# History rows gathered from a copy of the video table that ends in 128 spare last rows

## The chip, the cores and the metric

The kernel runs on one core of a Trainium2 chip. The metric is the device time of one execution in microseconds (us). Three runs of the kernel before gave 1263.64, 1257.6 and 1264.13 us, median 1263.64 us. The engines are TensorE (PE; its weight loads PEld), ScalarE (ACT), VectorE (DVE), GpSimd (POOL) and SyncE (SP); "POOLq" or "SPq" is the same engine issuing DMA.

## What is computed

A recommender scores 512 users. For each user 200 history ids pick rows of 64 float32 (256 bytes) of the video table `item_emb[0]`, which has V = 12500 rows (3.2 MB). A three-layer network scores each row against the user's target video, a masked softmax makes weights of the scores, and the weighted rows are summed. Author and tag tables are only averaged (done with one-hot counts). All that and 18 gathered categories then pass a cross network and a dense network.

```python
hist_emb = item_emb[0][hist_ids]                       # 512 x 200 rows of 64
attn_in = concatenate([q, hist_emb, q - hist_emb, q * hist_emb], -1)
score = mlp3(attn_in, A1, a1, A2, a2, A3, a3)[..., 0]
w = softmax(where(hist_mask <= 0, -1e9, score)) * maskf
hist_att = (w / max(w.sum(-1), 1e-6))[..., None] * hist_emb   # summed over the 200
```

The ids matter here. A negative id counts from the end of the table, and an id above 12499 reads the last row, 12499. Of the 200 history positions, 24 are drawn below 12500 or so, and the other 176 are drawn up to about 100000, so that 0.88 x 0.875 = 77% of all history ids end at row 12499. The category ids are drawn in the same way: user column 4 and item columns 4, 5 and 6 stay inside their tables, and of every other column some 87% are beyond the end and read one and the same last row.

## The kernel before

The 512 users are two halves of 256, handled side by side on the two halves of the partitions. NBLK = 16 blocks hold PB = 16 users of each half, 3200 tokens per half, that is CH = 25 columns of 128 tokens. For each block GpSimd issues 50 indirect DMAs (25 columns, 2 halves) of 128 rows each into the one buffer `emb`, 800 in all (helper `gather`, L387). Their indices come from `istage` (two buffers), which VectorE copies from `hidx`, a table of all ids that was clamped to 0..V-1 and transposed at the start. In the function `gather_block` GpSimd waits for `staged`, and for every four columns until TensorE has transposed the same columns of the block before (`emb_t`, transposes at L487), because `emb` is single. ScalarE moves the transposes to `embT` (L784).

TensorE then works through eight steps of two users a block: layer 1 (L499), layer 2 (L536), layer 3 (L545), one-hot counts of authors and tags (L511), the spread of the softmax weights (L559). ScalarE does each relu (L792, L809) and the count copies (L802), VectorE the weights `wq` (L1035), one-hots (L1044) and the softmax. In every second block, from block 2, step 0 also has a pooled product of 98 matmuls (L521, 8.09 us); these eight products serve as marks in the trace below.

Block 0 is written out, and during it the author and tag tables are loaded in 14 slices of 448 KB (SP, L333) into three slots of `embT`; a slot must be freed by VectorE (L1019) before SP issues the next slice, and ScalarE splits each slice into parts (L761, L766). Blocks 1 to 14 are loops of two blocks a turn on TensorE (one loop of four turns, one of three), ScalarE (seven turns) and VectorE; block 15 is written out. GpSimd's loop covers blocks 1 to 14 too, in seven turns. The loop of SP moves scores (`Sc<-srow`, L352) and loads masks. Instructions themselves come over the same 16 DMA engines, through the queues that the profile calls "instruction" (q8, pages of 16 KB, and q14, pages of 8 KB).

After the last history gather GpSimd issues a load of D1 (L415) and 68 gathers of categories from `cat_x`; SP loads the late weights after the last pooled product. The dense tail follows.

Of the kernel before, what the change touches and what calls it, by code (L numbers as in the profile page):

```python
# [24 lines left out]
ALU = mybir.AluOpType  # L25
ACT = mybir.ActivationFunctionType
AX_X = mybir.AxisListType.X
F32 = mybir.dt.float32
# [5 lines left out]
P = 128  # L34


def recommender(nc, user_cat, user_num, ctx_cat, ctx_num, hist_ids, author_ids, tag_ids, hist_mask,
# [44 lines left out]
    with ExitStack() as ctx:  # L82
        def sb(name, shape, dt=F32):
            return ctx.enter_context(nc.sbuf_tensor(name, shape, dt))
# [23 lines left out]
        istage = sb("istage", [P, 2, 2, CH], U32)  # L108
        qT = sb("qT", [P, HALF])
# [103 lines left out]
        hidx_ok = sem("hidx_ok")  # L213
        setT = sem("setT")
# [70 lines left out]
        SOFT = 15  # L285

# [8 lines left out]
        def _(sp):  # L295
# [25 lines left out]
            sp.wait_ge(ld_ids, 48)  # L321
            def load_slices(n0, n1):
                for n in range(n0, n1):
                    dst = slot[n % 3]
# [48 lines left out]
        def _(pool):  # L373
            pool.memset(ident[:, :], 0.0).then_inc(consts, 1)
            pool.memset(sel[0:32, :, :], 0.0).then_inc(consts, 1)
            pool.iota(iota_i, pattern=[[1, P]], base=0, channel_multiplier=0).then_inc(consts, 1)
            pool.wait_ge(consts, 3)
# [19 lines left out]
            def gather_block(b, u, first):  # L397
                pool.wait_ge(staged, b + 1)
                pool.sem_inc(turns, 1)
                for c in range(CH):  # L400
                    if not first and c % 4 == 0:
                        pool.wait_ge(emb_t, TG * (b - 1) + c // 4 + 1)
                        pool.sem_inc(turns, 1)
                    for h in range(2):
                        gather(emb[:, c, E * h:E * h + E], item_emb[0], istage[:, u, h, c:c + 1], got[c])

            gather_block(0, 0, True)
            with pool.Fori(1, NBLK - 1, 2) as b:
                gather_block(b, 1, False)
                gather_block(b + 1, 0, False)  # L410
            gather_block(NBLK - 1, 1, False)

# [498 lines left out]
        def _(dve):  # L911
# [13 lines left out]
            def clamp(f, i, w, signal=None):  # L925
# [3 lines left out]
                last = v.tensor_scalar(f, w, 0.0, float(V - 1), ALU.max, ALU.min)  # L929
# [3 lines left out]
            clamp(hid_f, hid_i, hid_w, hid_ok)  # L933
# [20 lines left out]
            for b in range(2):  # L954
                v.tensor_scalar(istage[:, b, :, :], hidx[:, :, CH * b:CH * b + CH], 1.0, None, ALU.mult).then_inc(staged, 1)
# [48 lines left out]
            assert n_set[0] == N_SET  # L1004
            dve.wait_ge(consts, 3)
# [101 lines left out]
            def stage(b, u):  # L1107
# [4 lines left out]
                v.tensor_scalar(istage[:, u, :, :], src, 1.0, None, ALU.mult).then_inc(staged, 1)  # L1112
# [178 lines left out]
```

## Time and profile before

| | |
|---|---|
| median of three runs | 1263.64 us |
| the profiled execution | 1263.63 us, span 1261.8 us |
| PE busy | 1072.6 us (85%) |
| POOL busy | 852.9 us (68%) |
| ACT busy | 755.3 us (60%) |
| DVE busy | 620.8 us (49%) |
| software DMA queue q0 (the gathers) | 28240 packets, 29.94 MB, 72.2% of the 16 engines' span |
| mean granted TensorE clock | 0.933 of full |

Busy time is summed over an engine's instructions; waits, register work and branches are not in it. The chain of waits follows back from the last instruction what released each step; "issue" in it is time in which an engine waited for nothing that the profile shows. The granted clock is a share of 2.4 GHz.

### The profile page before, as it was taken

The page shows a single profiled execution, that of the slowest core. Times are in us where ns is not written, and L with a number is a line of the kernel's source. Part 1 is how long each engine was busy: PE and PEld are TensorE (multiplying, and loading weights), DVE is VectorE, ACT ScalarE, POOL GpSimd, SP SyncE. Part 2 cuts the span into 40 slices and gives each one's busy share as a digit, 9 for nine tenths or more (in the row PEclk, how much of TensorE's full clock was granted, in tenths as well). Part 3 has the DMA queues.
Part 4 walks back from the last instruction along what each step waited for, and adds up shares of the span by engine and source line. Part 5 has one row for each costly group of instructions (what it writes and reads, how often), then busy time and mean ns, then how long its engine had stood idle before and what let it go on. Part 6 is the DMA issues. An engine that isn't in the chain of part 4 may idle for free.

```text
span 1261.8 us, 24474 instructions
## 1 busy us (share of the span) xinstructions
PE 1072.6 (85%) x7362; PEld 720.9 (57%) x7362; DVE 620.8 (49%) x1748; ACT 755.3 (60%) x1812; POOL 852.9 (68%) x882
## 2 busy tenths in 40 slices
PE   2456899982999679993999779995999799999998
PEld 1333567651676446762676446764676467666644
DVE  6433665550646436461646446462646364557420
ACT  3465777661767557672767557673767475677411
POOL 6777777773777747773777747775777677777710
PEclk9976899996999879996999889997999899999999
DMA  8888578887698858886688848886889888884420
GB/s 134 51 68 81 51 27 27 26 26 24 26 27 27 27 23 26 26 27 23 26 27 28 26 23 26 27 27 27 28 26 28 28 26 26 27 55 49 87 44 1
DMA packets 52027, 44.48 MB, mean 35 GB/s; under 512 B 18945, under 2 KB 36578, under 8 KB 51874
## 3 DMA queue, kind: packets, MB, share of 16 engines
q0 software_dynamic: 28240, 29.94, 72.2%
q1 hardware_dynamic: 21562, 12.57, 3.5%
q8 instruction: 75, 1.23, 0.4%
q14 instruction: 78, 0.64, 0.2%
q10 hardware_dynamic: 2072, 0.10, 0.1%
HBM read 42.14 MB, written 0.00 MB: 33 GB/s over the span
## 4 chain that ended last, share of the span: by engine, by line
PE 76%; issue 10%; DMA 7%; ACT 3%; DVE 2%; POOL 1%; SPq 0%; ACTq 0%; DVEq 0%; POOLq 0%
PE ps L536 28%; PE ps L499 15%; PE ps L511 13%; PE ps L521 5%; PE ps L545 5%; PE ps L487 4%; PE ps L664 2%; DMA embT<-in_L_rec_item_emb 2%; PE ps L559 2%; DMA Sc<-srow 2%; DMA parts<-in_L_rec_Wh 1%; POOL emb L387 1%; DMA emb<-in_L_rec_item_emb,istage 1%; ACT idT L773 1%; PE ps L715 1%
## 5 line engine op out<-in xcount | busy, mean ns | idle before, releaser
L387 POOL DMA_INDIRECT emb<-in_L_rec_item_emb,istage x800 | 778.9, 974 | 325.3 <-issue 236.1
L536 PE MATMUL ps<-h,A2s 128*128 128x400 f32 x1024 | 420.7, 535 | 35.0 <-ACT h L809 30.7
L792 ACT ACTIVATE h<-ps,qbias 128x200 f32<-128x200 f32 x1024 | 353.7, 433 | 149.0 <-PE ps L499 125.6
L1044 DVE TENSOR_TENSOR oh_lo<-ps,idT 100x1024 bf16<-100x1024 bf16 x242 | 166.9, 690 | 263.8 <-PE ps L511 263.4
L499 PE MATMUL ps<-embT,wq 64*128 64x200 f32 x2048 | 223.3, 355 | 54.3 <-issue 53.0
L536 PEld LDWEIGHTS ps<-h,A2s 128*128 128x128 f32 x1024 | 185.1, 201 | 138.2 <-issue 33.5
L511 PE MATMUL ps<-oh_hi,oh_lo 100*128 100x98 bf16 x2048 | 223.4, 290 | 27.5 <-issue 14.7
L511 PEld LDWEIGHTS ps<-oh_hi,oh_lo 100*128 100x128 bf16 x2048 | 184.4, 132 | 107.5 <-issue 93.6
L809 ACT ACTIVATE h<-ps,vecT 128x400 f32<-128x400 f32 x256 | 153.4, 599 | 137.4 <-PE ps L536 90.9
L499 PEld LDWEIGHTS ps<-embT,wq 64*128 64x128 f32 x2048 | 179.4, 195 | 93.9 <-issue 75.3
L802 ACT ACTIVATE cnt<-ps 128x392 bf16<-128x392 f32 x256 | 129.2, 505 | 61.0 <-PE ps L511 53.3
L1035 DVE SCALAR_TENSOR_TENSOR wq<-A1p,qT,ps 128x256 f32<-128x256 f32 x242 | 109.9, 477 | 104.7 <-PE ps L499 95.4
L1044 DVE TENSOR_TENSOR oh_hi<-ps,idT 100x784 bf16<-100x784 bf16 x242 | 134.3, 555 | 0.0
L1098 DVE CUSTOM_DVE_ANT_0 junk<-ps,embT 128x200 bf16<-128x200 f32 x256 | 83.1, 362 | 73.2 <-PE ps L559 73.2
L545 PE MATMUL ps<-h,A3s 128*32 128x400 f32 x512 | 59.4, 537 | 25.7 <-ACT h L809 25.2
L487 PE MATMUL ps<-ident,emb 128*128 128x128 f32 x400 | 71.8, 297 | 8.8 <-DMA emb<-in_L_rec_item_emb,istage 6.4
L487 PEld LDWEIGHTS ps<-ident,emb 128*128 128x128 f32 x400 | 47.8, 153 | 54.4 <-issue 40.1
L521 PEld LDWEIGHTS ps<-parts,cnt 128*128 128x128 bf16 x784 | 64.9, 98 | 3.1 <-ACT cnt L802 2.6
L784 ACT ACTIVATE embT<-ps 128x512 f32<-128x512 f32 (+1 forms) x112 | 61.6, 550 | 8.1 <-PE ps L487 8.1
L521 PE MATMUL ps<-parts,cnt 128*128 128x192 bf16 x784 | 66.0, 246 | 0.0
L820 ACT ACTIVATE srow<-ps,a3c 128x400 f32<-128x400 f32 x64 | 38.0, 594 | 39.2 <-PE ps L545 35.2
L664 PE MATMUL ps<-cnt,parts 128*128 128x512 f32 x104 | 47.0, 596 | 1.2 <-ACT cnt L899 1.2
(152 smaller groups left out, 497.7 us busy)
## 6 DMA issues: line engine op xcount, KB each, us to landing
emb<-in_L_rec_item_emb,istage POOLq DMA_INDIRECT x800, 8.5
embT<-in_L_rec_item_emb SPq DMA_DIRECT2D x12, 448.0 KB, 7.3
Sc<-srow SPq DMA_DIRECT2D x128, 3.1 KB
parts<-in_L_rec_D SPq DMA_DIRECT2D x1, 2048.0 KB, 11.3
parts<-in_L_rec_D POOLq DMA_DIRECT2D x1, 1280.0 KB, 20.1
embT<-in_L_rec_item_emb SPq DMA_DIRECT2D x2, 384.0 KB
parts<-in_L_rec_A SPq DMA_DIRECT2D x2, 256.0 KB, 4.9
mrow<-in_r_hist_mask SPq DMA_DIRECT2D x32, 12.5 KB
```

What stands on the lines that cost most here:

```text
L387: pool.indirect_dma_start(out=dst, out_offset=None, in_=table, in_offset=bass.IndirectOffsetOnAxis(ap=idx, axis=0)).then_inc(done, 16)
L487: i = nc.tensor.transpose(ps[:, BTR, P * n:P * n + P], emb[:, c, :], ident[:, :])
L499: i = mm(ps[:, BZ1 + 2 * (j % 2) + h, L * m:L * m + L], wq[E * h:E * h + E, j % 2, P * m:P * m + P], embT[E * h:E * h + E, u, L * j:L * j ...
L511: i = mm(ps[:, BCN, v:VS * NHI:VS], oh_lo[0:LH, j % 2, 2 * v + h, :], oh_hi[0:LH, j % 2, 2 * v + h, :], start=(h == 0), stop=(h == 1))
L521: i = mm(ps[:, bank, 0:3 * E], cnt[:, hi, :], parts[t][:, hi, :], start=(hi == 0), stop=(hi == NHI - 1))
L536: i = mm(z2, A2s[:, c, :], h1[:, j % 2, c, :], start=(c == 0), stop=(c == HK - 1))
L545: i = mm(ps[32 * n:32 * n + 32, BSC, 0:2 * L], A3s[:, :], h2[:, n, :], start=True, stop=True, tile_position=(0, 32 * n))
L792: i = nc.scalar.activation(h1[:, j % 2, m, L * h:L * h + L], ps[:, BZ1 + 2 * (j % 2) + h, L * m:L * m + L], ACT.Relu, bias=bias)
L802: nc.scalar.activation(cnt[:, :, v0:v0 + VS], ps[:, BCN, 0:VS * NHI].rearrange("p (h v) -> p h v", v=VS), ACT.Copy).then_inc(cn_mv, 1)
L809: nc.scalar.activation(h2[:, j % 4, :], ps[:, BZ2, 0:2 * L], ACT.Relu, bias=vecT[:, R_A2:R_A2 + 1]).then_inc(h2_ok, 1)
L1035: v.scalar_tensor_tensor(out=wq[:, j % 2, :], in0=A1p[:, :], scalar=q, in1=kA1 if const else A1hd[:, :], op0=ALU.mult, op1=ALU.add).then_i ...
L1044: i = v.tensor_tensor(oh[0:LH, j % 2, :, :].rearrange("l v (m d) -> l v m d", d=2), (kiota if const else iota)[0:LH, comp, 0:n].rearrange( ...
```

## The change

A DRAM tensor `spare` of V + 128 rows is added. While SP loads the table slices it also issues eight DRAM-to-DRAM copies of 1536 rows (393 KB) each of the video table, ahead of slices 4 to 11, and ahead of slice 3 one of the last 212 rows and one that writes the last row 128 times behind the table. GpSimd's blocks 0 and 1 are written out and still gather from the table itself; then GpSimd waits once for all ten copies, and its loop covers blocks 2 to 15 in seven turns and gathers from `spare`. The ids are no longer clamped at the top when `hidx` is made; instead VectorE's staging takes the smaller of the id and a bound: V-1 for blocks 0 and 1, and V-1+p in partition p for the others (`cap`). So an id beyond the table reads, in each of the 128 partitions, a row of its own, all with the same contents. The staging is the same number of instructions as before. GpSimd has one `iota` more, VectorE one small copy more. The loops of TensorE, ScalarE and VectorE and the number of gathers stay as they are.

```diff
+        cap_i = sb("cap_i", [P, 1], I32)
+        cap = sb("cap", [P, 1])
+        spare = nc.dram_tensor("spare", [V + P, E], F32).ap()
...
+        NCOPY = 8
+        CROWS = V // (NCOPY * P) * P
+        COPY0 = 3
...
+            def copy_rows(n):
+                r = slice(CROWS * n, CROWS * (n + 1))
+                sp.dma_start(spare[r, :].rearrange("(p b) e -> p (b e)", p=P),
+                             item_emb[0, r, :].rearrange("(p b) e -> p (b e)", p=P)).then_inc(copied, 16)
+
+            def copy_rest():
+                r = slice(CROWS * NCOPY, V)
+                sp.dma_start(spare[r, :], item_emb[0, r, :]).then_inc(copied, 16)
+                sp.dma_start(spare[V:V + P, :], item_emb[0, V - 1:V, :].to_broadcast([P, E])).then_inc(copied, 16)
+
             def load_slices(n0, n1):
                 for n in range(n0, n1):
+                    if COPY0 < n <= COPY0 + NCOPY:
+                        copy_rows(n - COPY0 - 1)
+                    if n == COPY0:
+                        copy_rest()
...
+            pool.iota(cap_i[:, :], pattern=[[0, 1]], base=V - 1, channel_multiplier=1).then_inc(cap_ok, 1)
...
-            def gather_block(b, u, first):
+            def gather_block(b, u, first, table):
...
-                        gather(emb[:, c, E * h:E * h + E], item_emb[0], istage[:, u, h, c:c + 1], got[c])
-
-            gather_block(0, 0, True)
-            with pool.Fori(1, NBLK - 1, 2) as b:
-                gather_block(b, 1, False)
-                gather_block(b + 1, 0, False)
-            gather_block(NBLK - 1, 1, False)
-
+                        gather(emb[:, c, E * h:E * h + E], table, istage[:, u, h, c:c + 1], got[c])
+
+            gather_block(0, 0, True, item_emb[0])
+            gather_block(1, 1, False, item_emb[0])
+            pool.wait_ge(copied, 16 * (NCOPY + 2))
+            with pool.Fori(2, NBLK, 2) as b:
+                gather_block(b, 0, False, spare)
+                gather_block(b + 1, 1, False, spare)
...
-            clamp(hid_f, hid_i, hid_w, hid_ok)
+            clamp(hid_f, hid_i, hid_w, hid_ok, float(1 << 24))
...
-                v.tensor_scalar(istage[:, b, :, :], hidx[:, :, CH * b:CH * b + CH], 1.0, None, ALU.mult).then_inc(staged, 1)
+                v.tensor_scalar(istage[:, b, :, :], hidx[:, :, CH * b:CH * b + CH], float(V - 1), None, ALU.min).then_inc(staged, 1)
...
+            dve.wait_ge(cap_ok, 1)
+            v.tensor_copy(cap[:, :], cap_i[:, :])
...
-                v.tensor_scalar(istage[:, u, :, :], src, 1.0, None, ALU.mult).then_inc(staged, 1)
+                v.tensor_scalar(istage[:, u, :, :], src, cap[:, 0:1], None, ALU.min).then_inc(staged, 1)
```

## Rows read from the trace of the kernel before

**Rows 1.** The page, chain that ended last, shares of the span by engine.

```profile
PE 76%; issue 10%; DMA 7%; ACT 3%; DVE 2%; POOL 1%; SPq 0%; ACTq 0%; DVEq 0%; POOLq 0%
```

**Rows 2.** Chain in order of time (start us, us, what): pooled products and issue pieces.

```profile
216.46 8.09 PE ps L521 x98
...
268.89 1.55 PE ps L499 x16
...
282.56 13.67 issue
...
301.86 10.26 issue
...
926.22 8.09 PE ps L521 x98
...
986.01 9.42 issue
...
1056.17 8.09 PE ps L521 x98
...
1178.45 8.09 PE ps L521 x98
```

**Rows 3.** Timeline of ACT and PE (start, us, engine, line, operation [idle before <-releaser]).

```profile
722.49 1.38 ACT L792 ACTIVATE h<-ps,qbias 128x200 f32<-128x200 f32 x4 [9.65 <-issue]
733.50 0.59 ACT L809 ACTIVATE h<-ps,vecT 128x400 f32<-128x400 f32 x1 [9.24 <-issue]
...
576.97 3.15 PE L499 MATMUL ps<-embT,wq 64*128 64x200 f32 x16 [7.46 <-issue]
860.80 3.15 PE L499 MATMUL ps<-embT,wq 64*128 64x200 f32 x16 [10.83 <-issue]
```

**Rows 4.** DMA share in tenths, 40 slices: 712 to 752 us, then 300 to 320 us.

```profile
DMA  9987997789968977967852000001013333253368
...
DMA  7779788939679989334320000000000000123122
```

**Rows 5.** Stages (us, busy of PE PEld DVE ACT POOL, PEclk, DMA share, GB/s).

```profile
164.00:282.00 118.00, 113.48 (x838) 78.48 (x836) 66.45 (x194) 82.38 (x209) 89.36 (x95) 0.99 0.88 27
1168.00:1182.00 14.00, 13.99 (x110) 10.59 (x111) 6.76 (x29) 8.45 (x21) 10.65 (x12) 1.00 0.16 30
```

**Rows 6.** DMA issues: the page's, then those of 1168 to 1182 us; us to landing.

```profile
emb<-in_L_rec_item_emb,istage POOLq DMA_INDIRECT x800, 8.5
embT<-in_L_rec_item_emb SPq DMA_DIRECT2D x12, 448.0 KB, 7.3
...
parts<-in_L_rec_item_emb,cat_x POOLq DMA_INDIRECT x12, 2.4
```

**Rows 7.** Timeline of POOL: two gathers of block 1, the first of block 2.

```profile
158.80 0.94 POOL L387 DMA_INDIRECT emb<-in_L_rec_item_emb,istage  x1 [0.30 <-issue]
160.05 0.94 POOL L387 DMA_INDIRECT emb<-in_L_rec_item_emb,istage  x1 [0.30 <-issue]
...
163.79 0.94 POOL L387 DMA_INDIRECT emb<-in_L_rec_item_emb,istage  x1 [0.30 <-PE ps L487]
```

**Rows 8.** Groups by line: busy us, mean ns of one | idle us before, releasers.

```profile
L387 POOL DMA_INDIRECT emb<-in_L_rec_item_emb,istage x800 | 778.9, 974 | 325.3 <-issue 236.1 <-PE ps L487 86.5 <-DVE istage L1112 2.7
```

**Rows 9.** Timeline of SP and ACT in block 0: slices, and ACT waiting for them.

```profile
99.94 0.37 SPq L333 DMA_DIRECT2D embT<-in_L_rec_item_emb  x1
...
103.03 28.15 SPq L333 DMA_DIRECT2D embT<-in_L_rec_item_emb  x4
...
107.15 0.95 ACT L761 ACTIVATE parts<-embT 128x896 bf16<-128x896 f32 x1 [5.42 <-DMA embT<-in_L_rec_item_emb]
114.24 0.94 ACT L761 ACTIVATE parts<-embT 128x896 bf16<-128x896 f32 x1
```

**Rows 10.** Timeline of POOL: the D1 load and the last category gather.

```profile
1119.99 0.93 POOL L415 DMA_DIRECT2D parts<-in_L_rec_D  x1
...
1205.06 0.94 POOL L387 DMA_INDIRECT parts<-in_L_rec_ctx_emb,cat_x  x1 [0.30 <-issue]
```

More of the change, by code:

```diff
@@ L213, in recommender @@
         hidx_ok = sem("hidx_ok")
+        cap_ok = sem("cap_ok")
+        copied = sem("copied")
         setT = sem("setT")
@@ L923, in _, with clamp @@
             chain(v.memset(nums[:, :, 18:19], 1.0))
-            def clamp(f, i, w, signal=None):
+            def clamp(f, i, w, signal=None, top=float(V - 1)):
                 chain(v.tensor_scalar(w, i, 0.0, float(V), ALU.is_lt, ALU.mult))
                 chain(v.tensor_tensor(w, i, w, ALU.add))
-                last = v.tensor_scalar(f, w, 0.0, float(V - 1), ALU.max, ALU.min)
+                last = v.tensor_scalar(f, w, 0.0, top, ALU.max, ALU.min)
                 chain(last) if signal is None else last.then_inc(signal, 1)
             dve.wait_ge(ld_hid, 16)
-            clamp(hid_f, hid_i, hid_w, hid_ok)
+            clamp(hid_f, hid_i, hid_w, hid_ok, float(1 << 24))
             dve.wait_ge(ld_cat, 48)
```

## The prediction

> **What bounds the kernel now.** I read the shares of the chain of waits first. TensorE holds three quarters of it, and the second entry is not an engine's work but "issue", 10% of the span, over 120 us [rows 1]. The chain in order of time shows where that is: two pieces of some 10 us in each turn of the loops, at the point where an odd block begins [rows 2]. The reader is to see that they come once per taken branch. I take the eight pooled products as marks. From the first to the last are 1178.45 - 216.46 = 961.99 us, seven intervals of two blocks. The last interval, which holds the loops' end and so no jump back on TensorE or ScalarE, is 1178.45 - 1056.17 = 122.28 us. Seven of those are 855.96 us, so 106.0 us are lost in six intervals, 17.7 us each; the smallest loss is that of the sixth, 1056.17 - 926.22 - 122.28 = 7.67 us [rows 2].
>
> Who waits there, the timeline tells: at 712 us ScalarE stands still for 9.65 us, does five instructions in 1.9 us and stands again for 9.24 us; TensorE at its own jumps stands 7.46 to 13.67 us [rows 2, 3]. No semaphore is named, and instructions come over the DMA engines, so I read this as waiting for code.
>
> The last view says what this waiting hangs on. In the stretch from 712 us one slice is 1 us. The DMA engines are 0.7 to 0.9 busy until slice 20, and empty from slice 22, that is at 734 us, because GpSimd has no free buffer and issues nothing; ScalarE starts again at 733.50 us [rows 3, 4]. The same holds at 301.86 us, where the second standstill of 10.26 us ends at 312.12 us; in slices of 0.5 us from 300 us the engines run empty at slice 21, at 310.5 us [rows 2, 4]. So a page of code seems to stand behind all the gathers that are under way.
>
> And those are slow. In the middle of the loops 95 gathers in 118 us keep the engines 0.88 busy, 1.09 us of all engines per gather, against one gather every 160.05 - 158.80 = 1.25 us: nearly saturated [rows 5, 7]. Twelve category gathers of the same form (128 rows of 256 bytes), of columns whose ids nearly all lie inside the tables, take 0.16 x 14 / 12 = 0.19 us each and land after 2.4 us instead of 8.5 us [rows 5, 6]. What differs is that 77% of the history ids read one row.
>
> The next bound behind this is GpSimd itself: 100 gathers x 1.25 us are 125 us for two blocks, against 122.28 us that TensorE needs [rows 2, 7]. It waits for TensorE for 86.5 us in all, mostly while TensorE stands [rows 8].
>
> **The change part by part.** The sum is made against the profiled execution, 1263.63 us (1.8 us outside the span), which is the median of the runs shown.
>
> Spread rows: in blocks 2 to 15 each of 128 partitions has its own last row. I take the price of the twelve quiet gathers, 0.19 us. The bounds are 0.19 us and today's 1.09 us. The 700 gathers then leave the engines some 15% busy, and landing falls from 8.5 to 2.4 us, 6.1 us less. TensorE hardly waits for a gather in the loops, so this alone gives nothing; what it frees is the code. TensorE's first standstill at the four jumps shown is 13.67, 7.46, 10.83 and 9.42 us, mean 10.3 us [rows 2, 3]; less 6.1 us of queue leaves 4.2 us. ScalarE's two standstills run beside and partly behind it, each 9 us before, some 3 us after; the second can peep out a little, while VectorE's lead of two users hides some. I take 4.5 us lost per jump, between 2 us and the 7.67 us that the cheapest jump costs already today. Six jumps: 27 us instead of 106.0 us, so 79 us are won. A slow stretch of TensorE is in this: the 16 matmuls behind a jump take 3.15 us, against 1.55 us elsewhere [rows 2, 3], and a shorter standstill can only shorten that.
>
> What is late next is GpSimd. By my numbers two blocks take 122.3 + 4.5 = 126.8 us on TensorE and 125 us on GpSimd. So TensorE stays the slower by a hair, and the gathers keep their lead. GpSimd's own floor for the whole kernel: block 2 begins at 163.79 us, 700 gathers x 1.25 us end at 1039 us, D1 and the 68 gathers take the 86 us from 1119.99 to 1205.06 and its end, and 56 us of tail come behind: 1181 us [rows 7, 10]. It is just below the forecast. Unless part of the tail moves ahead of the last gathers, it also caps the gain.
>
> The copies: 3.2 MB read and written by SP's queue, in block 0. Such a DRAM-to-DRAM copy is not in the trace. The nearest row is a slice of 448 KB, which lands after 7.3 us between hot gathers [rows 6]; a copy of 393 KB I put at 7.3 us, between 2 us and 15 us, as it also writes to DRAM. What it delays is the slices queued behind it. Those for which ScalarE waits are the even ones, such as slice 8, issued at 99.94 us and used at 107.15 us after 5.42 us of waiting; the copy before each was issued many us earlier, together with the slice before. The odd slices have the copy right ahead, but have slack: slice 9 is issued at 103.03 us and is used without waiting at 114.24 us, 11.2 us later [rows 9]. A copy of 4 us ahead of 7.3 us just fills that. I take 3 us for all of it, between 0 and 8 x 3 = 24 us. The SP queue also carries the first score moves; they are read only a block later.
>
> The new wait: behind `copied` on GpSimd stand all gathers of blocks 2 to 15, and behind them TensorE. Copy 8 is issued ahead of slice 11, about 117 us, and should land by 125 us or, at 15 us, by 132 us; the first gather behind it goes out at 163.79 us today [rows 7]. Over 30 us of slack, so nothing.
>
> The rest: the `iota` and the small copy lie in the start, the staging is one instruction as before, off every path, and GpSimd's loop makes seven turns as before. Zero, with a bound of 1 us to either side.
>
> Sum: 1263.6 - 79 + 3 = 1187.6, say **1188 us**. Its own range is 1170 (2 us a jump, no delay of the slices) to 1208 us (7.67 us a jump).
>
> The Trainium skill (DMA: Bandwidth & Descriptors, "Queues, rings and completion order") says that a DMA engine serves its queues in turn and changes after each packet, some 9 to 17 descriptors. By that a page of code would wait about a microsecond for a gather packet, not for the backlog, and nothing would be won: 1267 us. The stretch from 712 us speaks against it here [rows 3, 4]; it is the third rival.
>
> The same page ("Latency and other measured facts") tells of DMA copies with power-of-two row pitches that ran at 103 GB/s, at 214 after padding by 4 KiB, and at 97 after padding by 192 B: small shifts need not spread anything. The spare rows lie just 256 B apart. At 103 GB/s a gather's 32 KB would take an estimated 0.32 us; no run here shows it yet.
>
> **The rivals.** First, the spare rows stay half hot, since 128 neighbours fill only 32 KB while the twelve quiet gathers spread over whole tables. Nothing in the trace shows neighbours. With half the queue left (landing 5.4 us), a jump costs midway between 4.5 and 17.7 us, 11 us: 66 us lost instead of 27, and 1188 + 39 = 1227 us.
>
> Second, GpSimd becomes the bound. Its gathers average 974 ns over the span, not 940 [rows 8], when VectorE or a jump of its own holds it up: 100 x (0.97 + 0.30) = 127 us, plus a jump of 1 to 2 us, 128.5 us for two blocks. Seven times 1.7 us more than mine: 1200 us. For it speaks how near the two are, against it that GpSimd starts with a lead.
>
> Third, no relief: fetching code takes 10 us however empty the engines are, or the repeated row is not what makes gathers slow. Then 1263.6 + 3 = 1267 us. Against it stand the twelve gathers and the two standstills that end with the backlog.
>
> Fourth, slower than before: the copies land late and GpSimd's new wait holds block 2. From the wait's end T GpSimd needs 875 + 86 + 56 = 1017 us, so it costs as much as the jumps give back from about T = 247 us on; at 265 us the kernel takes 1282 us. For it speaks only that no such copy is in the trace; the copies would have to take eight times what I bound them at.
>
> **How the numbers follow.** Forecast 0.61 (1188), half hot 0.12 (1227), GpSimd 0.11 (1200), no relief 0.12 (1267), late copies 0.04 (1282). Half a per cent, 6.3 us, is about what a measurement of this kernel tells from no change; so faster 0.84, same 0.11 (most of the third), slower 0.05. The range is 1167 to 1238 us: below lies the case that the dense tail moves ahead of GpSimd's last gathers, above no relief and late copies.
>
> **What would show it.** Right, if q0's share falls from 72% to below 25% and gathers of blocks 2 to 15 land in under 3.5 us, "issue" in the chain falls from 10% to 4% or less, and the intervals between pooled products are 125 to 129 us, all alike. The first rival shows in a DMA share of 0.4 to 0.7; the second in TensorE waiting for the gathers and GpSimd never for TensorE; the third in a cool q0 with pieces of 10 us still there; the fourth in a gap of GpSimd ahead of block 2. Later slices would show as longer waits of ScalarE in block 0. I am wrong if the first pooled product moves from 216.46 us by over 10 us, or if the time leaves the range.

## The result: 6.5% faster, and the profile after

The changed kernel takes 1179.9 us (1179.33 to 1182.79), the kernel before 1263.53 us on the same chip: ratio 0.9353, interval 0.9321 to 0.9384. The forecast was 1188 us, with a range of 1167 to 1238 us. The profiled spans are 1261.8 and 1178.4 us, 83.4 us apart, and the rows below are of those two executions.

The page of the changed kernel, its span, the DMA line of the 40 slices, the gathers' queue, the chain's shares by engine, one group by line, and the DMA issues (the last number is the time to landing):

```profile
span 1178.4 us, 24486 instructions
...
DMA  8989842111111111111111111111111111115640
...
q0 software_dynamic: 28240, 29.94, 21.5%
...
PE 63%; POOL 18%; issue 7%; DMA 7%; ACT 3%; DVE 2%; SPq 1%; POOLq 0%; ACTq 0%; DVEq 0%
...
L410 POOL DMA_INDIRECT emb<-spare,istage x700 | 661.8, 945 | 213.3 <-issue 209.7
...
emb<-spare,istage POOLq DMA_INDIRECT x700, 2.4
embT<-in_L_rec_item_emb SPq DMA_DIRECT2D x12, 448.0 KB, 10.4
spare<-in_L_rec_item_emb SPq DMA_DIRECT2D x8, 384.0 KB, 17.5
...
emb<-in_L_rec_item_emb,istage POOLq DMA_INDIRECT x100, 14.0
```

The same 28240 packets and 29.94 MB of q0 now take 21.5% of the engines' span instead of 72.2%. The 700 gathers from the copy land after 2.4 us, where 8.5 us was the middle of all 800 before [rows 6]. In the line of tenths the cut is sharp: 8 and 9 through the first slices, in which blocks 0 and 1 still gather from the table, then 1 until the late weights are loaded. "Issue" has gone from 10% to 7% of the chain and POOL from 1% to 18% [rows 1].

The chain in order of time (start, us, what): the standstills at four of TensorE's jumps, one of ScalarE's (at 669.52 us, where TensorE passes from its first loop to its second), and one step at the end.

```profile
306.80 2.07 issue
...
426.81 2.34 issue
...
547.14 2.44 issue
...
669.52 1.68 issue
...
788.07 2.75 issue
...
1109.23 7.19 DMA parts<-in_L_rec_item_emb,cat_x
```

The standstills of 7.5 to 13.7 us [rows 2, 3] are now 1.7 to 2.8 us. The second piece of each turn, ScalarE's, is out of the chain.

The pooled products as marks, from TensorE's timeline: the first, the seventh and the eighth.

```profile
246.85 8.25 PE L544 MATMUL ps<-parts,cnt 128*128 128x192 bf16 x98
...
970.85 8.25 PE L544 MATMUL ps<-parts,cnt 128*128 128x192 bf16 x98
...
1087.00 8.25 PE L544 MATMUL ps<-parts,cnt 128*128 128x192 bf16 x98
```

| part of the span, us | before | after | difference | forecast |
|---|---|---|---|---|
| start to the first product | 216.46 | 246.85 | +30.4 | +3 |
| seven intervals | 961.99 | 840.15 | -121.8 | -79 |
| last product to the end | 83.35 | 91.4 | +8.0 | 0 |
| span | 1261.8 | 1178.4 | -83.4 | -76 |

(The marks before are read from the chain, those after from the timeline, which puts a product 0.17 us earlier.) So the sum came within 8 us of its goal, with three terms that were off: the loops gave 43 us more than forecast, the start and the tail took back 35 us more.

**The loops.** The last interval, which has no jump, is the measure for the others. Its row of windows (us, busy of PE PEld DVE ACT POOL, PEclk, DMA share, GB/s), of the kernel before and of the changed one; under each the same view of 260 to 960 us:

```profile
1056.17:1178.45 122.28, 118.29 (x871) 80.94 (x869) 69.21 (x208) 85.39 (x213) 92.07 (x98) 0.99 0.72 40
...
260.00:960.00 700.00, 606.99 (x4387) 418.95 (x4386) 345.15 (x996) 430.99 (x1082) 472.03 (x500) 0.92 0.80 26
```

```profile
970.85:1087.00 116.15, 115.98 (x870) 80.16 (x869) 68.71 (x208) 85.39 (x213) 88.12 (x94) 1.00 0.24 39
...
260.00:960.00 700.00, 685.47 (x5097) 471.69 (x5094) 408.80 (x1180) 509.11 (x1277) 529.35 (x561) 1.00 0.14 29
```

ScalarE is busy for 85.39 us in both last intervals: the same work. TensorE needs 118.29 and 115.98 us. But before, it also stood still for 3.99 us; after, for 0.17 us. Where it stood, its timeline before shows (two of three places):

```profile
1098.92 1.76 PE L499 MATMUL ps<-embT,wq 64*128 64x200 f32 x13 [2.03 <-issue]
...
1117.24 0.35 PE L559 MATMUL ps<-wpart,sel 96*128 96x200 bf16 x2 [1.39 <-issue]
```

These are no jumps back: the first lies inside block 14, in the last turn of the loop, the second where the loop has ended and block 15 begins, and no semaphore is named. So the interval that I took as free of the queue had 122.28 - 116.15 = 6.13 us of it.

The other intervals did not hold the same 6.13 us. The stretch from a product to the jump behind it, before, and the same stretch after:

```profile
369.58:429.35 59.77, 59.66 (x471) 42.46 (x469) 33.19 (x97) 41.37 (x104) 43.63 (x48) 1.00 0.88 27
```

```profile
367.02:426.81 59.79, 59.67 (x472) 42.47 (x469) 33.06 (x97) 41.38 (x104) 45.27 (x48) 1.00 0.14 29
```

It takes 59.8 us whether the DMA share is 0.88 or 0.14, and in intervals two to six it took 59.77 to 60.15 us before. Only in the first interval was it longer, 282.56 - 216.46 = 66.10 us [rows 2], and there the chain before runs over two score moves:

```profile
227.26 11.08 DMA Sc<-srow
...
244.30 13.93 DMA Sc<-srow
```

All else that the queue cost in these six intervals lies at the jump and behind it. Here are the six before and after, from the first product to the seventh:

```profile
216.46:1056.17 839.71, 732.74 (x5307) 505.26 (x5305) 418.64 (x1206) 521.72 (x1308) 574.17 (x608) 0.93 0.82 26
```

```profile
246.85:970.85 724.00, 709.47 (x5306) 490.49 (x5305) 418.53 (x1206) 521.87 (x1308) 547.56 (x580) 1.00 0.14 29
```

Against the quiet interval of 116.15 us the six lost 839.71 - 6 x 116.15 = 142.8 us before, and lose 27.1 us after. So 115.7 us are won in them, and 6.1 us in the last. TensorE stood still for 107.0 us and now does for 14.5 us; the rest, 23.3 us, is shorter busy time at a higher clock. The granted clock of the 700 us stretch went from 0.92 to 1.00 with the long standstills gone; the 16 matmuls behind the jump at 306.80 us take 1.74 us, where they took 3.15 us [rows 3]. That is part of the gain at the jumps.

**The start.** ScalarE's waits for the table slices, from the waits of each kernel (total us, times, longest), before and after:

```profile
ACT parts L761 <- DMA embT<-in_L_rec_item_emb: 22.2, 5, 8.1
```

```profile
ACT parts L784 <- DMA embT<-in_L_rec_item_emb: 50.8, 6, 18.2
```

That is 28.6 us more, nearly the 30.4 us by which the first product moved. The timeline of SP, ACT and POOL after shows the copies as they are issued, the longest of these waits, and GpSimd's first gather of block 2:

```profile
94.69 5.34 SPq L332 DMA_DIRECT2D spare<-in_L_rec_item_emb  x1
...
132.68 6.79 SPq L332 DMA_DIRECT2D spare<-in_L_rec_item_emb  x1
137.69 0.95 ACT L784 ACTIVATE parts<-embT 128x896 bf16<-128x896 f32 x1 [18.21 <-DMA embT<-in_L_rec_item_emb]
...
189.35 0.94 POOL L410 DMA_INDIRECT emb<-spare,istage  x1 [0.30 <-issue]
```

A copy lands after 17.5 us, above even my bound of 15 us. SP is held at the instruction itself for 3.5 to 6.8 us at five of the ten copies (some 0.6 us at the others), and the slice behind it is issued that much later and lands after 10.4 us instead of 7.3 us. GpSimd's new wait for the copies costs nothing: block 2's first gather goes out 0.30 us after the one before it. But that is 25.6 us later than before, at 189.35 us instead of 163.79 us [rows 7].

**The end.** From 189.35 us on GpSimd issues its gathers without a pause. It was idle for 213.3 us ahead of the 700 of them, and 700 x 0.30 = 210 us of that is the step that lies between any two. They end 875 us later, at 1064 us. That makes 125 us for two blocks, while TensorE needs 724.00 / 6 = 120.7 us: GpSimd is the slower of the two. TensorE never waits for a gather in the loops, because the gathers started with a lead, but that lead is used up at the end. The chain leaves TensorE in block 12 and follows GpSimd from there, and behind the last product TensorE waits for GpSimd's categories:

```profile
858.54 0.60 PE ps L510 x4
...
859.38 0.94 POOL emb L410
```

```profile
1116.55 1.09 PE L676 MATMUL ps<-ident,parts 128*128 128x128 f32 x4 [5.00 <-DMA parts<-in_L_rec_item_emb,cat_x]
```

The two engines end nearly level. In the repeat of this kernel on another chip the chain stays on TensorE (80%) and has GpSimd at 6% and "issue" at 3%.

### The profile page after: what moved, and what is told of

Its sections match the earlier page's. It is cut to its first block, busy times and chain, and to the rows that moved or that the text cites. A ratio compares the mean times of both kernels' runs of the same rounds, so it can differ in the third digit from the quotient of the medians.

```text
span 1178.4 us, 24486 instructions
## 1 busy us (share of the span) xinstructions
PE 1048.2 (89%) x7362; PEld 706.0 (60%) x7362; DVE 621.0 (53%) x1749; ACT 755.8 (64%) x1812; POOL 846.1 (72%) x883
## 3 DMA queue, kind: packets, MB, share of 16 engines
q0 software_dynamic: 28240, 29.94, 21.5%
## 4 chain that ended last, share of the span: by engine, by line
PE 63%; POOL 18%; issue 7%; DMA 7%; ACT 3%; DVE 2%; SPq 1%; POOLq 0%; ACTq 0%; DVEq 0%
PE ps L559 23%; POOL emb L410 14%; PE ps L522 12%; PE ps L534 11%; DMA embT<-in_L_rec_item_emb 5%; PE ps L544 4%; PE ps L568 4%; PE ps L510 3%; PE ps L687 3%; POOL parts L410 3%; PE ps L582 2%; DMA emb<-in_L_rec_item_emb,istage 1%; ACT idT L796 1%; DMA parts<-in_L_rec_item_emb,cat_x 1%; PE ps L738 1%
## 5 line engine op out<-in xcount | busy, mean ns | idle before, releaser
L410 POOL DMA_INDIRECT emb<-spare,istage x700 | 661.8, 945 | 213.3 <-issue 209.7
L559 PE MATMUL ps<-h,A2s 128*128 128x400 f32 x1024 | 412.5, 526 | 57.5 <-ACT h L832 56.3
L559 PEld LDWEIGHTS ps<-h,A2s 128*128 128x128 f32 x1024 | 180.8, 197 | 157.3 <-ACT h L832 58.8
L522 PE MATMUL ps<-embT,wq 64*128 64x200 f32 x2048 | 216.4, 347 | 17.4 <-issue 12.0
L534 PEld LDWEIGHTS ps<-oh_hi,oh_lo 100*128 100x128 bf16 x2048 | 180.4, 130 | 79.5 <-issue 65.7
L534 PE MATMUL ps<-oh_hi,oh_lo 100*128 100x98 bf16 x2048 | 217.3, 285 | 1.9 <-ACT cnt L825 1.8
L522 PEld LDWEIGHTS ps<-embT,wq 64*128 64x128 f32 x2048 | 173.3, 189 | 56.0 <-issue 34.4
L410 POOL DMA_INDIRECT emb<-in_L_rec_item_emb,istage x100 | 110.3, 1103 | 63.2 <-PE ps L510 33.6
L568 PE MATMUL ps<-h,A3s 128*32 128x400 f32 x512 | 56.5, 513 | 0.5
## 6 DMA issues: line engine op xcount, KB each, us to landing
embT<-in_L_rec_item_emb SPq DMA_DIRECT2D x12, 448.0 KB, 10.4
spare<-in_L_rec_item_emb SPq DMA_DIRECT2D x8, 384.0 KB, 17.5
```

The costliest lines, as they stand in the source:

```text
L410: pool.indirect_dma_start(out=dst, out_offset=None, in_=table, in_offset=bass.IndirectOffsetOnAxis(ap=idx, axis=0)).then_inc(done, 16)
L522: i = mm(ps[:, BZ1 + 2 * (j % 2) + h, L * m:L * m + L], wq[E * h:E * h + E, j % 2, P * m:P * m + P], embT[E * h:E * h + E, u, L * j:L * j ...
L534: i = mm(ps[:, BCN, v:VS * NHI:VS], oh_lo[0:LH, j % 2, 2 * v + h, :], oh_hi[0:LH, j % 2, 2 * v + h, :], start=(h == 0), stop=(h == 1))
L559: i = mm(z2, A2s[:, c, :], h1[:, j % 2, c, :], start=(c == 0), stop=(c == HK - 1))
L568: i = mm(ps[32 * n:32 * n + 32, BSC, 0:2 * L], A3s[:, :], h2[:, n, :], start=True, stop=True, tile_position=(0, 32 * n))
```

## The experiments

They ran on other chips than the first pair. Every chip's ratio is to the kernel before on that chip, and products are marks as above. The edits are against the changed kernel.

**One last row.** All 128 partitions get the same bound again; copies, wait and loops stay.

```diff
-            pool.iota(cap_i[:, :], pattern=[[0, 1]], base=V - 1, channel_multiplier=1).then_inc(cap_ok, 1)
+            pool.iota(cap_i[:, :], pattern=[[0, 1]], base=V - 1, channel_multiplier=0).then_inc(cap_ok, 1)
```

> The changed kernel with all ids beyond the table reading the one row 12499 again, in the copy (the bound is V-1 in every partition); copies and the wait for them stay. Theory (the repeated row makes the gathers slow, and code waits behind them): the intervals between pooled products go back from 120.0 us to some 137 us, q0's share from 21.5% to over 70%, and block 0 stays as long as in the changed kernel (first product at 247 us), so the time is 1263.6 + 30 = about 1290 us, slower than before. Rival (gathering from another tensor, or later ids, makes the difference): it stays near 1180 us. Rival (the time of block 0 came from something else than the copies): about 1263 us.

Measured: 1243.37 us, ratio 1.0189 (1.0149 to 1.023). Its page, the queue and the landing, and its row of the loops:

```profile
q0 software_dynamic: 28240, 29.94, 70.5%
...
emb<-spare,istage POOLq DMA_INDIRECT x700, 8.0
...
260.00:960.00 700.00, 637.61 (x4660) 440.04 (x4658) 371.02 (x1071) 461.01 (x1157) 500.05 (x530) 0.96 0.83 27
```

The chain shows pieces of 10.25 and 8.89 us in one turn again. So the repeated row makes the gathers slow, wherever the table lies; the copy as such brings nothing and costs some 24 us (1243.37 against 1219.54 us for the kernel before). As a ratio the expectation held (1290 / 1263.6 = 1.021), as a time it did not, since the kernel before is faster on this chip; the intervals are 133.6 us instead of 137. The six intervals with jumps lose 99.6 us in all against its last one (117.04 us).

**Eight rows, two rows.** Partition p reads spare row p mod 8, and in a later run p mod 2.

```diff
-            v.tensor_copy(cap[:, :], cap_i[:, :])
+            chain(v.tensor_scalar(cap_i[:, :], cap_i[:, :], 7, None, ALU.bitwise_and))
+            v.tensor_scalar(cap[:, :], cap_i[:, :], float(V - 1), None, ALU.add)
```

(The iota starts at 0 for it; 1 stands in place of 7 for two rows.)

> The changed kernel with eight spare rows in use instead of 128 (the bound is V-1 plus p modulo 8). Theory A (what counts is how many reads meet one row, some 9 ns each: 1.09 us for about 98 repeated rows): 12 repeats a row are far below the 1.25 us spacing, the gathers stay quiet (q0 under 30%) and the time is near 1180 us. Theory B (all rows of a small neighbourhood are served one after another): a 2 KB neighbourhood is hot like one row, q0 over 60%, about 1290 us. Between them, a share in proportion to a memory page of a few KB would give 1200 to 1250 us.

> The changed kernel with two rows in use (the bound is V-1 plus p modulo 2), where eight were as good as 128. If reads of one row are served one after another and two rows side by side, a gather keeps the engines busy about half of the 1.09 us of one row, some 0.5 us, below the spacing of 1.25 us: no queue builds, q0 at 35 to 45%, landing 2.5 to 3.5 us, time within 10 us of the changed kernel on the same chip (1165 to 1190 us). If two neighbouring rows (512 bytes) are one place for the memory, it runs like the kernel with one row, 25 us above the kernel before.

Measured: eight rows 1175.03 us, 0.9639 (0.9584 to 0.9693), q0 20.2%, landing 2.4 us. Two rows 1172.75 us, 0.9718 (0.9646 to 0.9789), q0 21.6%, landing 2.6 us, where 35% to 45% was expected. The rows of the loops, first eight, then two:

```profile
260.00:960.00 700.00, 686.67 (x5113) 472.78 (x5112) 411.68 (x1192) 511.12 (x1282) 529.35 (x561) 1.00 0.13 29
```

```profile
260.00:960.00 700.00, 685.01 (x5093) 471.49 (x5092) 409.37 (x1183) 508.78 (x1276) 529.54 (x560) 1.00 0.15 29
```

The DMA share is 0.13 and 0.15 against 0.14 with 128 rows and 0.83 with one. A price per repeat of a row, under which two rows would keep half of it, is excluded. What it is about one single row stays open.

**No copies.** The copies and the wait are gone, and blocks 2 to 15 gather from the table itself with the bound V-1-p. The attention is then over wrong rows; the traffic is that of the changed kernel.

```diff
-                    if COPY0 < n <= COPY0 + NCOPY:
-                        copy_rows(n - COPY0 - 1)
-                    if n == COPY0:
-                        copy_rest()
...
-            pool.wait_ge(copied, 16 * (NCOPY + 2))
```

> The changed kernel without the ten copies and without the wait for them: blocks 2 to 15 gather from the video table itself, with the bound V-1-p in partition p, so that ids beyond it read 128 different rows whose contents are not the last row's (the attention part of the output is of the wrong rows). It isolates the price of the copies. Theory (the copies make block 0 longer): the first pooled product comes back from 247 us to about 217 us, the intervals stay at 120 us, and GpSimd's floor falls with the start: 1178.4 - 30 = 1148 us of span, about 1150 us. Rival (block 0 is longer for another reason, such as the later clamp of the ids or chance in the hot queue): it stays near 1180 us.

Measured: 1149.04 us, 0.9428 (0.9393 to 0.9463), 26 us less than eight rows on the same chip. The first product comes at 208.29 us, with one row 244.42 us and with eight 243.22 us: the copies delay it by 35 to 36 us, of which 26 reach the end. What reaches the end is the delay of block 2's first gather: it goes out at 162.04 us here and at 184.47 us with eight rows, and from it to the end are 984.1 and 985.6 us. GpSimd's shares of the chain here:

```profile
PE 48%; POOL 32%; issue 11%; DMA 3%; ACT 2%; DVE 2%; POOLq 0%; SPq 0%; DVEq 0%
```

**Copies early, copies behind slice 2.** Can another place make them cheap? In the first, all ten stand right behind the load of the first mask, ahead of the waits for vectors and ids; in the second all ten stand behind slice 2.

```diff
+            for n in range(NCOPY):
+                r = slice(CROWS * n, CROWS * (n + 1))
+                sp.dma_start(spare[r, :].rearrange("(p b) e -> p (b e)", p=P),
+                             item_emb[0, r, :].rearrange("(p b) e -> p (b e)", p=P)).then_inc(copied, 16)
...
             sp.wait_ge(ld_vec, 16 * N_VEC)
             sp.wait_ge(ld_ids, 48)
```

> The changed kernel with all ten copies issued by the SyncE queue right behind the first mask load (about 9 us), ahead of the first table slice, instead of between the slices; blocks 0 and 1 still gather from the table itself. Theory (it is the copies' place in the slices' queue, between hot gathers, that lengthens block 0 by 30 us; alone they are quick, 3.2 MB at about 180 GB/s or 18 us): slice 0 comes up to 15 us later, but the later slices are free; first pooled product at 222 to 235 us, time 1155 to 1168 us. Rival (the bytes cost their time wherever they stand): near 1180 us.

> The changed kernel with all ten copies in one go right behind slice 2 (about 16 us), ahead of slice 3, so that ScalarE's small loads and slices 0 to 2 go first; blocks 0 and 1 gather from the table. In the run with all copies at 9 us the vector loads and the first slices stood behind the copies, and the first product came at 260 us. Theory (the copies must neither stand ahead of the vector loads nor between the later slices): the first product comes at 225 to 235 us, time 1155 to 1165 us. Rival (a copy is slow beside hot gathers wherever it stands, and the slices wait for it): first product near 247 us, 1175 to 1185 us.

Measured: early 1187.74 us, 0.9727 (0.9681 to 0.9773), which is 1% slower than eight rows on the same chip; first product 259.65 us. Behind slice 2: 1180.79 us, 0.9767 (0.972 to 0.9813), against the changed kernel's 1174.02 us on that chip (0.972, 0.9674 to 0.9765); first product 251.24 us. The timeline of SP with early copies, and ScalarE's waits for slices there:

```profile
9.66 5.00 SPq L329 DMA_DIRECT2D spare<-in_L_rec_item_emb  x8
...
29.62 86.45 SPq L348 DMA_DIRECT2D embT<-in_L_rec_item_emb  x7
```

```profile
ACT parts L777 <- DMA embT<-in_L_rec_item_emb: 84.5, 8, 32.6
```

The early copies were issued in 5 us, and yet ScalarE's waits grew to 84.5 us, because the slices start at 29.62 us behind the wait for the vectors and then land after 15.3 us amid block 0's slow gathers. My theory, that only the order on SP's queue costs, failed, in both runs (expected were first products at 222 to 235 and 225 to 235 us). A backlog outlives the copies: the last of them landed by 40 us, but of what was issued from 60 to 100 us the slices landed after 20.1 us and the gathers after 18.8 us, against 7.2 and 7.1 us in that stretch of the kernel before (on the first chip). So extra traffic is dear in front of hot gathers as well as among them. What keeps the backlog up was not tested. The 18 us expected for the copies by themselves was assumed, not read from a row.

The changed kernel itself stood beside these runs, as the measure of that chip:

> The changed kernel itself, unchanged, beside the other three. On the chip of the second set of runs the kernel before took 1219.5 us instead of 1263.5. If what differs between chips is how fast the repeated row is served, the changed kernel, whose loops are quiet, should come out nearly alike on any chip (1165 to 1182 us, the rest being block 0), and the gain shrinks with the kernel before alone. If chips differ as a whole, its ratio stays 0.935 wherever it runs.

It took 1174.02 us there; its copies landed after 13.7 us and its slices after 11.0 us.

**All blocks from the copy.** If so, blocks 0 and 1 should be made quiet too. One DMA copies 97 rows per partition and two more the rest and the spare rows, right behind the category ids; GpSimd waits for them ahead of block 0, and the bound is made first.

```diff
-            gather_block(0, 0, True, item_emb[0])
-            gather_block(1, 1, False, item_emb[0])
             pool.wait_ge(copied, 16 * (NCOPY + 2))
+            gather_block(0, 0, True, spare)
+            gather_block(1, 1, False, spare)
...
-                v.tensor_scalar(istage[:, b, :, :], hidx[:, :, CH * b:CH * b + CH], float(V - 1), None, ALU.min).then_inc(staged, 1)
+                v.tensor_scalar(istage[:, b, :, :], hidx[:, :, CH * b:CH * b + CH], cap[:, 0:1], None, ALU.min).then_inc(staged, 1)
```

> All blocks, 0 and 1 too, gather from the copy with spread rows. The table is copied by one large DMA (97 rows or 24.8 KB a partition), one of the last 84 rows and one of the spare rows, issued right behind the category ids (about 4 us), and GpSimd waits for them ahead of block 0. Theory (block 0 is long because slices, copies and code stand behind hot gathers; without these both copies and slices are quick): GpSimd starts some 10 to 15 us later, but block 0 shrinks by more; first pooled product at 200 to 215 us, q0 about 13%, time 1130 to 1150 us. Rival (the copy costs its bytes and the vector loads queue behind it, as when all copies came early): GpSimd starts 20 us later and nothing is won, 1165 to 1190 us.

Measured: 1152.15 us (1151.25 to 1153.32), 0.9538 (0.9493 to 0.9583), which is 1.9% below the changed kernel's 1174.02 us on that chip, just above the range expected, and the fastest of the versions that do the whole computation. Its page (chain by engine, DMA issues) and GpSimd's first gather:

```profile
PE 50%; POOL 29%; issue 10%; ACT 4%; DMA 3%; DVE 2%; SPq 1%; POOLq 0%; ACTq 0%; DVEq 0%
...
emb<-spare,istage POOLq DMA_INDIRECT x800, 2.4
embT<-in_L_rec_item_emb SPq DMA_DIRECT2D x12, 448.0 KB, 3.8
...
spare<-in_L_rec_item_emb SPq DMA_DIRECT2D x1, 3104.0 KB, 12.6
```

```profile
18.83 0.94 POOL L404 DMA_INDIRECT emb<-spare,istage  x1 [3.08 <-DMA spare<-in_L_rec_item_emb]
```

3.1 MB land in 12.6 us on quiet engines, less than 393 KB beside hot gathers (17.5 us), and GpSimd waits 3.08 us for them. Slices land after 3.8 us, ScalarE waits 11.5 us for them instead of 50.8, and the first product comes at 213.07 us. Three things changed together here: the gathers of blocks 0 and 1, the copies' place, and their number.

The same with the copies behind slice 2, to see what now bounds:

> As the kernel in which all blocks gather from the copy, but with the three copies issued behind slice 2 (about 16 us) instead of behind the category ids. Theory: the vector loads and slices 0 to 2 go first, GpSimd starts block 0 at 30 to 36 us instead of 19; block 0 then runs without hot gathers; first product at 205 to 220 us, time 1140 to 1155 us. If the early place was better for GpSimd's start than bad for the loads, the kernel with the copies behind the category ids is the faster of the two by 5 to 10 us.

Measured: 1166.43 us, 0.9651 (0.9606 to 0.9695), above the 1140 to 1155 us expected. GpSimd's first gather waits 18.35 us for the copy and goes out at 34.22 us, 15.4 us later than in the other; the time is 14.3 us longer, though the first product is only 2.5 us later (215.57 us). From the first gather to the end are 1149.1 - 18.83 = 1130.3 us and 1164.7 - 34.22 = 1130.5 us. So GpSimd's string of gathers is the bound there. Counted from block 2's first gather, the end comes after 983.5 to 989.7 us in every version whose gathers are quiet from there on, and also with hot even blocks below; with hot odd blocks it is 1008.0 us, with one row 1061.7 us.

**Hot odd blocks, hot even blocks.** One kind of block reads one row, the other spreads. TensorE's jump is at the start of an odd block, while GpSimd fetches for a later one.

```diff
-                v.tensor_scalar(istage[:, u, :, :], src, cap[:, 0:1], None, ALU.min).then_inc(staged, 1)
+                v.tensor_scalar(istage[:, u, :, :], src, cap[:, 0:1] if u == 0 else float(V - 1), None, ALU.min).then_inc(staged, 1)
```

(This is hot odd blocks; u == 1 for hot even ones.)

> The changed kernel with the blocks 3, 5, ..., 15 reading the one last row again and the blocks 2, 4, ..., 14 the spread rows (copies and waits as in the changed kernel). TensorE's and ScalarE's jumps stand at the beginning of odd blocks, when GpSimd issues the last gathers of that odd block and then the first eight of the even one behind it. Theory (a page of code waits behind the gathers under way at that moment): the first standstill at each jump comes back (6 to 10 us), the second, which fell among the even block's gathers, stays short (under 4 us); intervals between pooled products about 125 to 130 us. Rival (the jumps cost what all gathers' slowness costs on average): both standstills come back at half their size.

> The mirror: blocks 2, 4, ..., 14 read the one last row, blocks 3, 5, ..., 15 the spread rows. Theory: at the jump the gathers under way are the quiet ones of the odd block, so the first standstill is short (2 to 4 us), and the first eight hot gathers of the even block come too late or too few to hold more than the second (up to 6 us); intervals about 120 to 126 us, so this kernel is faster than the one with hot odd blocks by 15 to 40 us, though both send the same number of hot gathers (seven blocks against seven). Rival (the total of slow gathers counts): the two are equal.

Measured: odd 1192.73 us, 0.9884 (0.9826 to 0.9941), six intervals lose 52.1 us; even 1173.85 us, 0.9727 (0.9669 to 0.9785), they lose 27.3 us. The ten microseconds ahead of a jump, hot odd blocks, then hot even blocks, and the 700 us of the latter:

```profile
290.00:300.00 10.00, 9.99 (x71) 6.54 (x70) 6.43 (x23) 7.60 (x20) 7.56 (x9) 1.00 0.82 27
```

```profile
290.00:300.00 10.00, 9.99 (x71) 6.43 (x71) 6.38 (x22) 7.62 (x20) 7.56 (x9) 1.00 0.12 29
...
260.00:960.00 700.00, 686.82 (x5095) 472.43 (x5093) 410.03 (x1188) 508.27 (x1276) 529.55 (x560) 0.99 0.42 29
```

Hot even blocks have the busier queue over the whole kernel (42.8% of the span against 39.9%) and are 18.9 us faster. What a jump costs thus hangs on what is under way at that moment (0.82 against 0.12), not on the mean load. With hot odd blocks TensorE's standstills are only 2.7 to 4.1 us, and ScalarE's first is 3.3 us: the 6 to 10 us that were expected do not come back, and the intervals are 124.8 us on average, just under the 125 to 130 expected. So the load at the jump costs something, but half a kernel of hot blocks does not rebuild the old standstills.

**The kernel before, profiled on another chip.** Its edit undoes the whole change.

> The kernel before itself, profiled on another chip. Its time fell from 1263.5 us on the first chip to 1205 to 1220 us on the three later ones, while the changed kernel went from 1180 to 1174 us only. Theory (chips differ in how fast they serve the repeated row, not in the engines): on a chip where it takes about 1210 us the last interval between pooled products is 122 us as on the first chip, and the other six lose together some 60 us instead of 106; q0's share is below 72% and the standstills are shorter. Rival (the whole chip is quicker): the last interval is shorter too, by 4%.

Measured: 1218.17 us, ratio 1.0005 (0.9972 to 1.0039). The last interval:

```profile
1011.61:1128.92 117.31, 116.14 (x870) 80.09 (x869) 68.76 (x208) 85.39 (x213) 84.05 (x90) 1.00 0.61 39
```

The expectation of 122 us for it, and of some 60 us lost at the jumps, missed: it is 117.31 us, with 102 us lost. TensorE is as fast as on the first chip (116.14 against 115.98 us after), so it is the queue that differs: the gathers land after 7.4 us here and 8.5 us there, the slices after 4.1 and 7.3 us [rows 6]. In all, q0's packets take 855 us of the engines here (70.5% of 1212.7 us) and 911 us there. Against the quiet 116.15 us the six intervals lose 806.19 - 696.9 = 109.3 us here and 142.8 us there. Not all of it is at jumps here: TensorE also stood for 5.24 us in the second product and for 3.55 us at 987.41 us. Why the hot row is dearer at one time than at another stays open, and it is not the chip alone: on chip 2 the kernel before took 1219.54 us in one set of runs and 1205.11 us in another. It decides how much the change brings: 6.5% on the first chip, 2.8% on the one of the repeat.

## Why the prediction was right, and where it wasn't

1. **Spread rows make quiet gathers: right.** Landing 2.4 us and q0 at 21.5%, as said (under 3.5 us, under 25%). One last row alone brings the slow queue back (70.5%). The first rival, half hot, is out: share 0.14, where it wanted 0.4 to 0.7. The Trainium skill (DMA: Bandwidth & Descriptors, "Latency and other measured facts") has a copy with a row pitch of 4 MiB that a padding of 192 B did not make faster. For the gathers here a shift of 256 B was enough, with two rows as with 128 (landing 2.6 and 2.4 us).
2. **A jump waits behind the gathers under way: right for what is left, too small for what it cost before (point 3).** Against the interval without a jump, six intervals lose 840.15 - 7 x 116.15 = 27.1 us, 4.5 us each; I had 27. The third rival, no relief, is out, and hot odd against hot even blocks (52.1 against 27.3 us lost) shows that the load at the jump counts more than the mean. What a page of code waits for in a queue was not seen directly; only the coincidence in time was.
3. **The base interval: wrong.** "The last interval holds no jump, 122.28 us; seven of those are 855.96 us." It held 6.13 us of the same queue, in code without a branch, visible in its own row: a DMA share of 0.72 and 3.99 us in which TensorE was not busy. I took an interval as clean because it had no jump, and not because it had no load. The stretches ahead of the jumps held nothing of the kind (59.77 us before, 59.79 us after); by the dirty base the loss of the six intervals was put at 106.0 us, where it was 142.8 us, 23.8 us a turn and not 17.7. Some 6 us of it were the score moves of the first interval, which the sum did not have. In all 42.9 us more gain; so the intervals with jumps are 119 to 122 us and not 125 to 129.
4. **The copies: the price was wrong, by 27 us.** "A copy of 393 KB I put at 7.3 us", 3 us for all, bound 24 us. It was 17.5 us a copy and 30.4 us at the first product, beyond the bound and beyond my own mark of 10 us. The bound counted how much later one slice lands; it left out that SP is held at the copy itself (3.5 to 6.8 us) and that copies and hot gathers slow each other and the slices. A single row (448 KB in 7.3 us amid hot gathers) was taken over for a copy that reads and writes DRAM; how much of the difference is the writing and how much the deeper queue was not separated. Block 2's first gather moved by 25.6 us, and by the account of the end above that is what the finish had to follow.
5. **The new wait: right, nothing.** Block 2's first gather follows the one before it by 0.30 us, at 189.35 us. The fourth rival is out.
6. **GpSimd's floor: two terms wrong, and the wrong engine called the slower.** I put 56 us behind the last category gather. It is issued at 1149.18 us and the end is at 1178.4 us, 29 us later, because the first steps of the dense tail move ahead of it, as the prediction held possible. The floor also started at 163.79 us in the prediction and in truth at 189.35 us. These two, -27 and +25.6 us, cancel: the floor of 1181 us was met by luck (span 1178.4 us). "TensorE stays the slower by a hair" failed: two blocks take 120.7 us on TensorE and 125 us on GpSimd. The second rival is half true. GpSimd never waits for TensorE, as its sign says, and has its part in the finish; but TensorE does not wait for the gathers in the loops, and the price of 1200 us did not come, as GpSimd's mean fell to 945 ns. The 8.0 us of the tail, costed at nothing, are the other end of this: TensorE waits 5.00 us for a category gather that took 7.19 us to land from 1109.23 us. Those columns still repeat one row, and the late weights are on the engines at the same time (DMA share 0.87 from 1100 to 1116 us); which of the two made it slow was not tested.
7. **"Issue" at 4% or less: missed.** It is 7%. The jumps are down to 1.7 to 2.8 us; most of the rest are the pieces of 0.30 us between GpSimd's gathers, which count as issue as the chain runs over them from 859 us on. In the repeat, where it stays on TensorE, it is 3%. The mark was poorly chosen.

The three misses partly cancel: -42.9, +27.4 and +8.0 us, -7.5 in sum. The time fell near the forecast by that, not by its terms.

## What to carry to other kernels

When many indices of a gather clamp to one row, give that row a second home, or a few, and clamp each partition to its own: two rows brought what 128 did. Code, slices and small transfers share the engines with such gathers, so look for their waits as "issue", at jumps above all. Take as base only a stretch in which the engine does not stand still, and compare it with the same code in another turn. Put bulk copies where the DMA engines are quiet, even if that makes the first user wait 3 us, and recheck which engine bounds afterwards: here it is GpSimd's 1.25 us per gather as much as TensorE.

## What the runs showed of the hardware beyond that

- A gather of 128 rows costs the 16 DMA engines some 1.09 us when most of its ids read one row [rows 5, 7]. In the loops after, at a share of 0.14 and a gather each 1.25 us, everything together costs 0.18 us. It is a step between one row and two, not a slope.
- A DRAM-to-DRAM copy of 3.1 MB lands in 12.6 us on quiet engines; 393 KB beside hot gathers take 17.5 us, and the issuing instruction is held for up to 6.8 us.
- A taken branch still costs 2.1 to 2.8 us of standstill on TensorE at a DMA share of 0.14, and a turn 4.5 us with what follows from it.
- TensorE also stood now and then away from jumps while the queue was hot (0.4 to 2.0 us in the last interval, once 5.24 us in the repeat of the kernel before); no such stop is left where it is quiet. Most stretches without a jump had none even at a DMA share of 0.88.
- The price of the hot row differs: landing 8.5 and 7.4 us for the kernel before on two chips and 8.0 us for the run with one row on a third, with the engines' own times alike.
